# Redistributing the matmul parts of a stage over its steps: down projection in steps 13 to 15, more of the next chunk's projections in steps 11 and 12

**Profiler page.** The page is one execution under the profiler, slowest core; times in us unless marked ns, Lnnn a source line. Parts: engine busy times, 40 slices in busy tenths (PEclk is TensorE's granted clock), DMA queues, the critical chain, the costliest instruction groups (busy, mean ns, idle before and its releaser), DMA issues.

```text
span 2855.6 us, 34171 instructions; the slowest of 8 cores (2831.2 to 2855.6 us)
## 1 busy us (share of the span) xinstructions
PE 1968.8 (69%) x8790; PEld 888.7 (31%) x8790; DVE 1968.3 (69%) x2207; ACT 1475.8 (52%) x2413; POOL 1295.5 (45%) x1113
## 2 busy tenths in 40 slices
PE   0364447555545787866497889986976799596987
PEld 0121123222212333332243334432433344242333
DVE  0143548676678886698578888894898889884440
ACT  0144559666544458875454457764443567440440
POOL 0023437444444664433365665664665656582000
PEclk9986779776767998987799999998988899798999
DMA  9768988666565556566946552247455222746576
GB/s 121 169 160 167 211 206 271 187 172 168 149 160 173 174 147 199 164 184 168 223 138 207 166 152 78 74 108 182 151 172 164 76 80 78 167 153 219 178 191 192
DMA packets 417901, 464.05 MB, mean 163 GB/s; under 512 B 283568, under 2 KB 329008, under 8 KB 417072
## 3 DMA queue, kind: packets, MB, share of 16 engines
q1 hardware_dynamic: 416640, 440.76, 54.7%
q0 software_dynamic: 1072, 21.10, 6.2%
HBM read 369.51 MB, written 100.79 MB: 165 GB/s over the span
## 4 chain that ended last, share of the span: by engine, by line
PE 33%; DVE 18%; DMA 15%; ACT 12%; issue 10%; SPq 6%; DVEq 5%; POOL 1%; ACTq 0%; POOLq 0%
PE ps L1321 9%; DVE H_t L1218 9%; PE ps L1342 6%; DMA w_s<-wv 4%; PE ps L1286 4%; DMA xt<-x 4%; ACT a_t L897 4%; PE ps L1331 4%; PE u_ps L1368 3%; SPq L744 3%; PE y_ps L1353 3%; PE ps L1295 2%; ACT pf L973 2%; DVE diag L1176 2%; DVE p16a L1199 1%
## 5 line engine op out<-in xcount | busy, mean ns | idle before, releaser
L864 POOL TENSOR_TENSOR hc<-H_t,Cb 128x512 bf16<-128x512 f32 x1024 | 1211.0, 1187 | 1170.7 <-DVE H_t L1218 1163.0
L1218 DVE TENSOR_TENSOR_SCAN H_t<-a_t,h_state,u_ps 128x512 f32<-128x512 f32 x1024 | 1250.6, 1263 | 199.9 <-PE u_ps L1368 94.1
L897 ACT ACTIVATE a_t<-dtb,A_all 128x512 f32<-128x512 bf16 x1024 | 680.6, 713 | 188.4 <-DVE H_t L1218 187.6
L1368 PE MATMUL u_ps<-diag,wT 128*128 128x256 bf16 x2048 | 349.2, 299 | 407.2 <-DVE H_t L1218 406.5
L1321 PE MATMUL ps<-wF,xqF 128*128 128x512 fp8e4 x2048 | 490.2, 394 | 62.9 <-ACT gu L943 52.5
L1353 PE MATMUL y_ps<-hc,ident 128*128 128x512 bf16 x1024 | 335.0, 412 | 137.3 <-DVE ysum L1209 70.9
L1368 PEld LDWEIGHTS u_ps<-diag,wT 128*128 128x128 bf16 x2048 | 198.5, 104 | 625.1 <-issue 537.7
L891 ACT COPY h_state<-H_t 128x2 f32<-128x2 f32 x384 | 72.7, 189 | 501.4 <-DVE H_t L1218 500.0
L1321 PEld LDWEIGHTS ps<-wF,xqF 128*128 128x128 bf16 x2048 | 205.4, 101 | 305.0 <-issue 106.0
L1295 PE MATMUL ps<-xnF,wI 128*128 128x512 bf16 x768 | 233.7, 461 | 92.0 <-DMA wI<-win_s 62.7
L1286 PE MATMUL ps<-xs,wF 128*128 128x512 bf16 x1024 | 280.0, 430 | 8.0 <-ACT gu L943 3.8
(11 more groups left out here) (81 smaller groups left out, 1344.3 us busy)
## 6 DMA issues: line engine op xcount, KB each, us to landing
wF<-wq_s SPq DMA_DIRECT2D x144, 512.0 KB, 3.9
wI<-win_s SPq DMA_DIRECT2D x128, 256.0 KB, 4.8
wF<-wdt_s SPq DMA_DIRECT2D x64, 512.0 KB, 4.9
pf<-w_g SPq DMA_DIRECT2D x64, 512.0 KB, 5.8
pf<-w_u SPq DMA_DIRECT2D x64, 512.0 KB, 5.5
wF<-wout_s SPq DMA_DIRECT2D x64, 512.0 KB, 4.5
xt<-w_d SPq DMA_DIRECT2D x64, 512.0 KB, 4.6
xt<-x SPq DMA_DIRECT2D x32, 512.0 KB, 6.4
```

The source lines that it names most:

```text
L864: gp.tensor_tensor(blk(hc, t % RC), blk(H_t, t % RH), blk(Cb, t % N), ALU.mult).then_inc(s_hc, 1)
L897: sc.activation(blk(a_t, tau % RA), blk(dtb, k % 3), ACTF.Exp, scale=A_all[:, tau % SL:tau % SL + 1]).then_inc(s_exp, 1)
L1218: ve.tensor_tensor_scan(blk(H_t, tau % RH), blk(a_t, tau % RA), u_tile(tau), h_state[:, at:at + 1], ALU.mult, ALU.add).then_inc(s_scan, 1)
L1368: m = te.matmul(u_ps[:, at:at + 256], blk(wT[k % 3], b, 128), diag[:, dg:dg + 256], start=True, stop=True)
```

**Timings so far.**

| quantity | value |
|---|---|
| time, median of 3 runs | 2857.16 us (2855.17 to 2862.16) |
| profiled execution | 2857.12 us, span 2855.6 us |
| PE busy (TensorE matmul) | 1968.8 us, 69% |
| DVE busy (VectorE) | 1968.3 us, 69% |
| ACT busy (ScalarE) | 1475.8 us, 52% |
| POOL busy (GpSimd) | 1295.5 us, 45% |
| L1218, the scan on DVE, x1024 | 1250.6 us, 1263 ns each |
| L1342, the d matmuls on PE, x1024 | 244.1 us, 391 ns each |
| chain that ended last | PE 33%, DVE 18%, DMA 15%, ACT 12% |

**Computes.**

```python
# x: (8, 2048, 1024); inner sizes: E = 2048, N = 16 states, FFN 4096
h = layernorm(x)
x_ssm, z = split(h @ W_in.T)                   # "x" and "z" projections
B, C = x_ssm @ W_B.T, x_ssm @ W_C.T
dt = softplus(x_ssm @ W_dt.T + b_dt)           # "dt" projection
s = exp(dt * A) * s + dt * B * x_ssm           # the scan, over time, for 16 states
y = (sum_n(s * C) + x_ssm * D) * silu(z)
x = x + (y @ W_out.T) * sigmoid(output_gate)   # "o" projection
h = act_quant(layernorm(x))
g = silu(h @ Wq_gate.T) * (h @ Wq_up.T)        # "g" and "u" projections
out = x + act_quant(g) @ Wq_down.T             # "d" projection
```

**Patch.** In the second to fourth stage, `nx` gives two x/z parts fewer to each of the steps 3 and 4, and two more to each of the steps 11 and 12. `nf` gives no d parts to step 12, where there were 8, and 10, 11 and 11 to the steps 13, 14 and 15, where there were 8 each. In the last stage there are no x/z parts, so that only the d parts move. Everything placed by these slots moves with them.

```diff
-        nx = [6, 2, 2, 6, 6, 0, 0, 0, 0, 0, 0, 6, 4, 0, 0, 0]
-        nf = [3, 6, 7, 0, 0, 11, 11, 11, 11, 10, 10, 0, 8, 8, 8, 8]
+        nx = [6, 2, 2, 4, 4, 0, 0, 0, 0, 0, 0, 8, 6, 0, 0, 0]
+        nf = [3, 6, 7, 0, 0, 11, 11, 11, 11, 10, 10, 0, 0, 10, 11, 11]
```

**Outcome.** Change in run time: +1.2%.

The changed kernel takes 2892.76 us (median of 4 runs, 2891.18 to 2899.3), the kernel before, run beside it, 2859.66 us: the ratio is 1.012, interval 1.0096 to 1.0144. The change makes the kernel about 33 us slower. In some runs of this study one half of the chip had a lower granted clock; the comparisons leave them out, and of the run with the earlier eviction only the profiled execution is used.

What follows compares the result with a forecast made beforehand. Vector work with the scans and TensorE's matmul parts were taken as the limits within a step; plus 1 us in each of the second and third stages and plus 6.5 in the last gave 2865 us, range 2848 to 2882.

Steps and rivals of the forecast that it cites:

- steps 13 to 15: Second and third stage: steps 13 and 14 plus 9 us, step 15 plus 2; last stage: steps 13 to 15 plus 10.
- The last stage: Step 12 falls from 26.1 to about 22.5 us, minus 3.5; eight parts in steps 13 to 15, plus 10; sum plus 6.5.
- Steps 11 and 12 in the other two stages: Second and third stage: step 12 falls by 14 us, step 11 grows by 6 as the wait moves there; minus 8 together.
- Steps 3 and 4: Second and third stage: these steps lose four parts, estimated at minus 2 us in each stage.

**Why the prediction was wrong.**

The prediction was 2865 us, 8 us slower than the kernel before, with 2848 to 2882 as its range. The measured time is 2892.76 us, 33 us slower. The direction was right; one term, steps 13 to 15, was 21 us too small, and three smaller errors (6.5 and 4 us too little, 6.5 too much) partly cancel.

**The main cause.** Moving the 32 d parts of a stage (the down projection, 8 matmuls in a part) from four steps into three made steps 13 to 15 longer by 18.9, 17.2 and 16.6 us in the three stages that have them, 52.7 in all, and steps 11 and 12 gave back only 19.5. With the down projection moved and the projections left in place the kernel was as slow, 2892.78 us; with the down projection left in place in the last stage alone it took 2875.68. Of the 52.7 us about 20 come from the order of the parts, with gaps and clumps on TensorE; the other 32 remain with the order mended or, in the last stage, are nearly all time in which TensorE is busy.

**Steps 13 to 15, the step that failed.** The prediction counted 9 us for five more parts in steps 13 and 14 and 2 for step 15, 11 in each of two stages, and 10 in the last stage: 32 us. It took each part at its 1.8 us on TensorE, as if parts could stand anywhere in a step, and had no term for the banks. They can't stand anywhere: an output of d needs two of the three PSUM banks that are left for parts, and the next must wait until VectorE has evicted it. With 8 parts in a step this wait fell on the step's boundary, where dt parts filled it. With 10 and 11 it fell inside the steps, left pairs of scan slots without parts (5 of 24) and then put up to four parts into one pair, for 7.07 us, while the scan waited. In steps 13 and 14 of the third stage TensorE was idle for 8.3 of 70.6 us. With the same parts in another order, which leaves no gap and no clump, it was idle for less than 0.1 of 61.5 us, and the two steps took 61.5 us in both stages instead of 72.5 and 70.8. The reverse holds too: the kernel before, with gaps made by order alone, grew from 54.8 to 64.3 us in these two steps of the third stage, and by a ratio of 1.0084 as a whole. So about 20 of the 52.7 us are order (113.3 and 111.5 us against 102.3 in each of the two stages). About 16 in the same two stages remain with the order mended, where the prediction had 22, and 16.6 in the last, where it had 10: without the order its 32 us would have been nearly the sum, though not the shares.

The Trainium skill, in "PSUM — Partial Sum Buffer", section "Specifications (TRN2)", gives 8 banks of 512 FP32 values in a partition; the program's tiles take four for the scan's input, one for its output and three for the parts, so no fourth is left by that figure; no run here shows it. In "Perfetto Trace Analysis", section "Matmuls", it asks for independent groups of matmuls to rotate through banks, so that an eviction overlaps the next group. The trace agrees: in the kernel with the mended order, where dt parts in another bank stand between two outputs of d, PE was busy for 31.01 of 31.01 us in step 14 of the third stage.

**The last stage.** The prediction let its step 12 fall from 26.1 to 22.5 us and charged 10 of the 14.4 us of matmul time for steps 13 to 15. Step 12 stayed (26.0 and 26.3 us by the median), step 11 grew from 41.1 to 43.8, and steps 13 to 15 took 16.6 more. The sum of PE's busy time in steps 13 to 15 rose from 58.6 to 73.9 us in the slowest cores of the two traces, 15.3 us: nearly all of the growth is matmul work, and the slack that the prediction subtracted could not be used. PE's idle time in these steps changed little (5.4 us before, 6.8 after). Whether a better order could use it stays open, since the one try, an earlier eviction, brought a new wait.

What held step 12 was first of all a load, and not the number of its matmuls. A step ends with the gated output yb of its block, on GpSimd, which needs the gate block szb from DRAM. In step 11 GpSimd waited for the load of szb, with its products hc of the scan behind it in its order. TensorE's matmuls on hc waited for those, the matmuls for u_ps (the scan's input) stood behind them, and the scan waited for u_ps. The row of GpSimd before the change, then those of the changed kernel along this chain:

```profile
2497.43 1.15 POOL L873 TENSOR_TENSOR yb<-ysum,szb 128x512 bf16<-128x512 f32 x1 [11.98 <-DMA szb<-sz_s]
...
2519.03 1.15 POOL L873 TENSOR_TENSOR yb<-ysum,szb 128x512 bf16<-128x512 f32 x1 [16.76 <-DMA szb<-sz_s]
2520.14 8.93 POOL L864 TENSOR_TENSOR hc<-H_t,Cb 128x512 bf16<-128x512 f32 x8
2522.55 1.01 PE L1353 MATMUL y_ps<-hc,ident 128*128 128x512 bf16 x2 [18.07 <-POOL hc L864]
2523.35 1.06 PE L1368 MATMUL u_ps<-diag,wT 128*128 128x256 bf16 x4
2524.59 2.45 DVE L1218 TENSOR_TENSOR_SCAN H_t<-a_t,h_state,u_ps 128x512 f32<-128x512 f32 x2 [16.58 <-PE u_ps L1368]
```

The wait for szb was 7.1 to 12.4 us in the eight cores before, and 13.1 to 18.7 us after. Its load stood in the one queue of SyncE behind the transposing loads of q2F, the quantised product that d multiplies (start and length in us, first before and then after):

```profile
2483.20 10.72 SPq L744 DMA_TRANSPOSE q2F<-q_s  x2
2494.68 0.39 SPq L670 DMA_DIRECT2D szb<-sz_s  x1
2497.78 0.51 SPq L634 DMA_DIRECT2D wF<-wdt_s  x1
...
2492.37 5.23 SPq L634 DMA_DIRECT2D wF<-wdt_s  x1
2506.11 7.73 SPq L744 DMA_TRANSPOSE q2F<-q_s  x2
2515.10 0.39 SPq L670 DMA_DIRECT2D szb<-sz_s  x1
```

Loads are placed from the slots of their parts, and with the d parts the load of a dt weight block moved too: before it stood behind szb, now it stands ahead of the transposing loads and took 5.23 us. So by these rows the change lengthened the wait; of the scan's 16.58 us, 11.0 lie in step 11 and 5.6 in step 12. With the old list in the last stage alone, which brings the old order of these loads back, the wait was 8.7 to 12.2 us. Later in step 12 the matmuls of dt, 16 in 3.62 us before, took 5.60 us in the changed kernel, and VectorE waited 3.65 us for the matmuls of y behind them; the granted clock of the step was 0.72, before 0.85. The chain is read from the rows; no run moved the loads alone.

**Steps 11 and 12 in the other two stages.** The prediction had step 12 fall by 14 us and step 11 grow by 6, minus 8 in each stage. In the third stage step 12 fell by 15.8 (40.5 to 24.7) and step 11 grew by 6.0 (47.6 to 53.6). In the second, step 12 fell by 11.9 and step 11 lost 0.9. So the sum of this step held, 22.5 us back where 16 were predicted, but step 11 grew in the third stage alone. There the wait moved into step 11 as argued: VectorE's wait for ScalarE's copy of the state, 8.59 us in step 12 before, was 7.1 us in step 11 and 0.3 in step 12, with a DMA share of 1.03 in step 11. The rows of steps 11 and 12 after the change:

```profile
DVE H_t L1218 <- ACT h_state L891: 7.1, 1, 7.1
...
DVE H_t L1218 <- ACT h_state L891: 0.3, 1, 0.3
```

With the projections moved alone, steps 11 and 12 grew by 8.7 and 9.4 us, and with the d parts moved alone they gave 16.6 and 11.2 us back; so what came back came from the d parts that left step 12.

**Steps 3 and 4.** The prediction took 2 us off in each of the two stages for the four parts that they lose. In the second stage they stayed at 38.3 and 38.6 us (step 3, before and after) and 24.4 and 24.3 (step 4), in the third likewise: work taken from TensorE there bought nothing. The stretches of the two steps in the third stage before the change (bounds and length in us, busy us and count of PE, PEld, DVE, ACT and POOL, then granted clock, DMA share and GB/s):

```profile
1655.67:1693.98 38.31, 27.43 (x124) 12.68 (x123) 35.37 (x46) 18.41 (x39) 21.59 (x19) 0.87 0.61 152
1693.98:1718.34 24.36, 22.64 (x120) 11.46 (x119) 21.84 (x20) 24.09 (x40) 19.50 (x19) 1.00 0.51 152
```

In step 3 it is VectorE that fills the time, 35.37 of 38.31 us. In step 4 TensorE's 22.64 us fell to 20.77 after the change, while VectorE's 21.84 stayed at 22.06; that VectorE sets this step too is read from these sums and was not tested.

**What to carry to other kernels.**

Where parts share a few accumulator banks in a fixed order, a list of parts per step is only half of the cost: look at where each output ends, what waits for its banks there, and what work in another bank can stand in the gap. Before taking work out of a step that looks idle, find which wait ended last in it; here a small load behind long transposing loads in one queue held the step, and taking matmuls out of it gave nothing. Loads that are placed from the slots of matmuls move with them, and so do the waits behind them. And an eviction placed earlier frees a bank earlier only if the matmuls are done by then; in an engine with a fixed order it otherwise becomes a wait for everything behind it.

**What the runs showed of the hardware that was not expected.**

Two transposing loads of q2F held SyncE's queue for between 7.73 and 15.30 us in the rows above, and small transfers behind them left only afterwards; a wait of 16.58 us of the scan came, through GpSimd and TensorE, from a load of szb that took 0.39 us to issue. And order alone, with no matmul added or removed, raised PE's idle time in one step from 1.8 to 5.5 us and its busy time from 27.20 to 31.23 us, with the granted clock at 0.91 of full where the step had 1.00 before.
